# Searching one expert's threshold first, and the other three beside its products

## The diff under test

- Expert 0 is searched for alone, in six rounds of 5 bits with 32 lanes (128 partitions hold four groups of 32). Its threshold stands on every partition, so it is compared with the probabilities without a transpose, and flags, prefix and slots are made for 16 columns instead of 64.
- The four-expert search (ten rounds of 3 bits) stays, with its flags and slots, for experts 1 to 3. Its steps are placed by hand between expert 0's work on VectorE; its TensorE operations stand between expert 0's products.
- h's high part is made by ScalarE, after Gelu, instead of by VectorE.
- `WARM` is 4 instead of 9. Expert 0's loops over blocks are written out; the weight magnitudes of W2, the gathers and the scatters of expert 0 are reordered; small matrices are filled earlier or between the rounds.

```diff
+DIGIT0 = 5
+LANES0 = 1 << DIGIT0
+ROUNDS0 = 6
-WARM = 9
+WARM = 4
+AFTER_UP = {5: 3, 7: 4, 10: 5, 12: 6, 15: 7}
 # TensorE
-            for r in range(ROUNDS):
+            for r in range(ROUNDS0):
                 pe.wait_ge(b_spot, r + 1)
-                nc.tensor.matmul(ps[:, PC, 0:LANES], group16[:, :], spot[:, :], start=True, stop=True).then_inc(b_lane_n, 1)
+                nc.tensor.matmul(ps[:, PC, 0:LANES0], add16[:, :], spot[:, :], start=True, stop=True).then_inc(b_lane_n, 1)
...
-            pe.wait_ge(b_thr, 1)
-            nc.tensor.transpose(ps[:, PW, 0:P], base[:, 0:1].bitcast(F32).to_broadcast([P, P]), ident).then_inc(b_thrall, 1)
...
-            nc.tensor.matmul(ps[:, PF, 0:2 * E * TT], tri16[:, :], f, start=True, stop=True).then_inc(b_prefix, 1)
-            nc.tensor.matmul(ps[:, PG, 0:2 * E * TT], ones16[:, :], f, start=True, stop=True).then_inc(b_prefix, 1)
+            nc.tensor.matmul(ps[:, PG, 0:2 * TT], ones16[:, :], flags[:, :, 0, :], start=True, stop=True).then_inc(b_prefix, 1)
+            nc.tensor.matmul(ps[:, PF, 0:2 * TT], less16[:, :], flags[:, :, 0, :], start=True, stop=True).then_inc(b_prefix, 1)
+
+            def others_round(r):
+
+                pe.wait_ge(g_spot, r + 1)
+                nc.tensor.matmul(ps[:, bank_of(r), 0:LANES], group16[:, :], g_spot_t[:, :], start=True, stop=True).then_inc(g_lane_n, 1)
...
             def first_tokens():
 
+                others_round(0)
                 pe.wait_ge(c_w1hi, START + CT)
-                top_everywhere(2, 1, PC)
                 keep_warm(WARM)
+                others_round(1)
                 pe.wait_ge(b_taken, 2)
...
+            def first_up():
+
+                for b in range(HB, HT):
...
+                    if b in AFTER_UP:
+                        others_round(AFTER_UP[b])
...
-            up_product(0, 1)
-            next_expert(0)
+            first_up()
+            down_block(0, 0, {6: lambda: others_round(8), 13: lambda: others_round(9)})
+            others_threshold()
+            down_block(0, 1, {2: others_prefix})
+            next_list(0)
+            down_block(0, 2)
+            down_block(0, 3, {5: lambda: tokens(1, range(CT))})
 # ScalarE, gelu_and_w2
-                        nc.scalar.activation(w2_hi[:, bass.ds(at, 1), :].rearrange("p a d -> p (a d)"),
-                                             w2_raw[:, bass.ds(at, 1), :].rearrange("p a d -> p (a d)"),
-                                             ACT.Copy, scale=down[:, 1:2]).then_inc(c_w2hi, 1)
...
                         nc.scalar.activation(h_f[:, q, :], ps[:, PH[q], :], ACT.Gelu,
                                              scale=up[:, 0:1]).then_inc(c_gelu, 1)
+                        act.wait_ge(c_gelu, START + e * HT + at + 1)
+                        nc.scalar.activation(h_hi[:, bass.ds(at, 1), :].rearrange("p a d -> p (a d)"), h_f[:, q, :],
+                                             ACT.Copy, scale=h_down[:, 0:1]).then_inc(c_hhi, 1)
+                        act.wait_ge(c_down, START + 2 * e + 2)
+                        nc.scalar.activation(w2_hi[:, bass.ds(at, 1), :].rearrange("p a d -> p (a d)"),
+                                             w2_raw[:, bass.ds(at, 1), :].rearrange("p a d -> p (a d)"),
+                                             ACT.Copy, scale=down[:, 1:2]).then_inc(c_w2hi, 1)
 # VectorE
+            dve.wait_ge(b_thr, 1)
+            least = base[:, 0:1].bitcast(F32)
+            nc.vector.tensor_scalar(flags[:, 0, 0, :], prob[:, :, 0], least, None, ALU.is_gt).then_inc(b_flags, 1)
...
             slots(0)
             take_list(0)
+            others_count(0)
+            h_scales(0)
+            others_step(0)
+            others_count(1)
+            others_step(1)
+            others_count(2)
+            first_lows(0, 1)
+            first_lows(2, 3)
+            w1_low(0, (0,))
...
+            others_count(3)
+            first_halves(0, 1)
+            w1_low(0, (2,))
+            others_step(3)
+            others_count(4)
+            first_halves(2, 3, 4, 5)
+            others_step(4)
...
+            others_count(9)
+            row_scale(0)
+            others_step(9)
+            others_flags()
+            take_y(0, 0)
+            others_places()
```

More of the change, by code:

```diff
@@ L67, in shift, with shift0 @@
     return DIGIT * (ROUNDS - 1 - r)
+def shift0(r):
+    return DIGIT0 * (ROUNDS0 - 1 - r)
 def tiles_of(g):
@@ L117, in constant_table @@
     lane = np.arange(P, dtype=np.int32)[:, None] % LANES
-    t[:, C_LANE:] = np.concatenate([lane << shift(r) for r in range(ROUNDS)], 1).astype(np.int32).view(np.float32)
+    t[:, C_LANE:C_ONE0] = np.concatenate([lane << shift(r) for r in range(ROUNDS)], 1).astype(np.int32).view(np.float32)
+    t[:, C_ONE0:C_LANE0] = np.tile(np.eye(LANES0), (P // LANES0, 1))
+    lane = np.arange(P, dtype=np.int32)[:, None] % LANES0
+    t[:, C_LANE0:] = np.concatenate([lane << shift0(r) for r in range(ROUNDS0)], 1).astype(np.int32).view(np.float32)
     return t
@@ L148, in program @@
         ones16 = sb("ones16", [P, P], BF16)
+        less16 = sb("less16", [P, P], BF16)
+        add16 = sb("add16", [P, P], F16)
+        ones_row = sb("ones_row", [P, 2 * TT])
         ones32 = sb("ones32", [P, P])
@@ L215, in program @@
         spent = h_f[:, :, :].rearrange("p a c -> p (a c)").bitcast(BF16).rearrange("p (a c) -> p a c", a=2)
+        beside = [at[0]]
         hot = part(arena, at, (TT, P), F16)
         assert at[0] <= 24 * 1024
+        counted = [beside[0]]
+        g_spread = part(arena, beside, (TT // Q * P,))
+        g_scratch = part(arena, beside, (TT // Q * P,), BF16)
+        assert beside[0] <= at[0]
+        g_tot = part(arena, counted, (2 * E * TT,))
+        g_inc = part(arena, counted, (2 * E * TT,))
+        g_pre = part(arena, counted, (2 * E * TT,))
         bn1 = sb("bn1", [P, TT, 6])
@@ L349, in program @@
         b_lanes = sem("lanes_filled")
+        b_prob = sem("probs_ready")
+        g_wide = sem("others_wide_probs_ready")
+        g_lanes = sem("others_lanes_filled")
+        g_copied = sem("others_lanes_copied")
+        g_cand = sem("others_cand_ready")
+        g_cnt = sem("others_count_ready")
+        g_spot = sem("others_counts_placed")
+        g_reached = sem("others_lanes_reached")
+        g_lane_n = sem("others_lanes_counted")
+        g_digit = sem("others_digit_ready")
+        g_base = sem("others_base_ready")
+        g_next = sem("others_next_base_ready")
+        g_thr = sem("others_threshold_ready")
+        g_thrall = sem("others_threshold_everywhere")
+        g_flags = sem("others_flags_ready")
+        g_prefix = sem("others_prefix_ready")
         b_cand = sem("cand_ready")
@@ L613, in _ @@
-            nc.tensor.transpose(ps[:, PW, 0:P], base[:, 0:1].bitcast(F32).to_broadcast([P, P]), ident).then_inc(b_thrall, 1)
-            pe.wait_ge(b_flags, START + 2)
-            f = flags[:, :, :, :].rearrange("p a e t -> p (a e t)")
-            nc.tensor.matmul(ps[:, PF, 0:2 * E * TT], tri16[:, :], f, start=True, stop=True).then_inc(b_prefix, 1)
-            nc.tensor.matmul(ps[:, PG, 0:2 * E * TT], ones16[:, :], f, start=True, stop=True).then_inc(b_prefix, 1)
+                if r == ROUNDS0 - 2:
+                    pe.wait_ge(g_wide, 1)
+                    for i in range(TT // Q):
+                        last = nc.tensor.transpose(ps[:, GS, i * P:(i + 1) * P], prob_w[:, i, :], ident)
+                    last.then_inc(g_lanes, 1)
@@ new lines, in others_threshold, with others_prefix @@
+            def others_threshold():
+                pe.wait_ge(g_thr, 1)
+                nc.tensor.transpose(ps[:, GW, 0:P], base[:, 1:2].bitcast(F32).to_broadcast([P, P]), ident).then_inc(g_thrall, 1)
+            def others_prefix():
+                pe.wait_ge(g_flags, 2)
+                f = flags[:, :, :, :].rearrange("p a e t -> p (a e t)")
+                nc.tensor.matmul(ps[:, GF, 0:2 * E * TT], tri16[:, :], f, start=True, stop=True).then_inc(g_prefix, 1)
+                nc.tensor.matmul(ps[:, GG, 0:2 * E * TT], ones16[:, :], f, start=True, stop=True).then_inc(g_prefix, 1)
@@ L700, in first_group, with up_product @@
                     last.then_inc(c_h, 1)
-            def up_product(e, first=0):
+            def first_up():
+                for b in range(HB, HT):
+                    q, n = b % HB, 0
+                    if q == 0:
+                        pe.wait_ge(c_w1lo, START + b // HB + 1)
+                    pe.wait_ge(c_gelu, START + b - HB + 1)
+                    for k in range(CT):
+                        for w, t in ((w1_hi, tok_hi), (w1_hi, tok_lo), (w1_lo, tok_hi)):
+                            last = nc.tensor.matmul(ps[:, PH[q], :], w[:, k, b * P:(b + 1) * P], t[:, k, :],
+                                                    start=n == 0, stop=n == 3 * CT - 1)
+                            n += 1
+                    last.then_inc(c_h, 1)
+                    if b in AFTER_UP:
+                        others_round(AFTER_UP[b])
```

(140 more changed lines are left out.)

174 lines of the change are left out of this document (93 added, 81 removed).

## What the kernel has to compute

```python
x = x + tanh(g_xattn) * wkv(time_decay, time_first, layernorm(x), ctx)      # 8 x 256 x 512
flat = layernorm(x).reshape(2048, 512)
logits = flat @ Wg + bg                                  # 4 experts
top_vals, top_idx = top_k(logits, 2); probs = softmax(only those two)
for i in range(4):
    score = where(expert i is one of the token's two, probs[:, i], -inf)
    sel_p, sel_idx = top_k(score, 512)                   # ties go to the lower index
    h = gelu(flat[sel_idx] @ W1[i])                      # 512 x 512 x 2048
    out = out.at[sel_idx].add(h @ W2[i] * sel_p)         # 512 x 2048 x 512
x = x + tanh(g_ffn) * out
```

## Where the time went without the edit

| | before |
| --- | --- |
| time of the runs, us | 487.35 |
| profiled execution, us | 487.14 |
| its span, us | 485.3 |
| TensorE busy, us (share) | 414.9 (85%) |
| VectorE busy, us (share) | 313.8 (65%) |
| ScalarE busy, us (share) | 263.7 (54%) |
| GpSimd busy, us (share) | 106.2 (22%) |
| mean granted TensorE clock | 0.952 |
| chain that ended last: PE, DVE | 73%, 19% |

### Its profile

One profiled execution on the slowest core, in us unless ns is written; L12 is line 12 of the kernel. 1 busy time (PEld: TensorE's weight loads), 2 busy tenths in 40 slices (PEclk: granted clock), 3 DMA queues, 4 the chain that ended last, 5 costly groups with the idle time before them and its releaser, 6 DMA issues.

```text
span 485.3 us, 7222 instructions
## 1 busy us (share of the span) xinstructions
PE 414.9 (85%) x2032; PEld 200.9 (41%) x2032; DVE 313.8 (65%) x601; ACT 263.7 (54%) x411; POOL 106.2 (22%) x122
## 2 busy tenths in 40 slices
PE   2586877710399999999999999999999999999992
PEld 2343343310174444444444444444444444444440
DVE  7999999988659994374797156379715637770000
ACT  6578888998227546942554793254479325440000
POOL 0777756601120004121000502100050210001111
PEclk9999998955599999999999999999999999999997
DMA  7894120599025307557000926600092310000211
GB/s 258 334 360 161 43 88 1 187 345 355 22 66 198 150 0 279 176 155 257 0 1 15 384 59 211 200 0 0 14 382 58 43 23 0 0 0 5 40 23 22
DMA packets 23126, 59.62 MB, mean 123 GB/s; under 512 B 1280, under 2 KB 1408, under 8 KB 21056
## 3 DMA queue, kind: packets, MB, share of 16 engines
q1 hardware_dynamic: 19008, 50.15, 27.7%
q0 software_dynamic: 3664, 8.65, 8.6%
q10 hardware_dynamic: 432, 0.54, 0.3%
HBM read 46.76 MB, written 12.58 MB: 122 GB/s over the span
## 4 chain that ended last, share of the span: by engine, by line
PE 73%; DVE 19%; issue 4%; ACT 1%; POOL 1%; DMA 1%; DVEq 0%; POOLq 0%
PE ps L732 34%; PE ps L717 32%; DVE arena L1164 6%; DVE arena L1183 2%; PE ps L678 2%; DVE arena L1194 2%; DVE arena L1422 2%; DVE bn L1149 1%; PE ps L649 1%; PE ps L655 1%; DMA small<-in_scalars 1%; DVE arena L1477 0%; DVE arena L1171 0%; PE ps L670 0%; PE ps L609 0%
## 5 line engine op out<-in xcount | busy, mean ns | idle before, releaser
L732 PE MATMUL ps<-arena 128*128 128x512 f16 x768 | 167.4, 379 | 0.0
L717 PE MATMUL ps<-arena,early 128*128 128x512 f16 x720 | 156.1, 379 | 0.0
L732 PEld LDWEIGHTS ps<-arena 128*128 128x128 f16 x768 | 74.9, 98 | 88.6
L717 PEld LDWEIGHTS ps<-arena,early 128*128 x720 | 70.5, 98 | 84.9
L954 ACT ACTIVATE arena<-ps,up 128x512 f32<-128x512 f32 x64 | 44.0, 687 | 82.1 <-PE ps L717 74.4
L1548 DVE TENSOR_SCALAR arena<-ps,yscale 128x512 f32<-128x512 f32 x16 | 12.0, 750 | 77.7 <-PE ps L732 57.4
L949 ACT ACTIVATE arena<-rows,down x64 | 45.6, 712 | 30.1 <-PE ps L732 30.1
L1107 POOL DMA_INDIRECT result<-arena,idx x16 | 26.0, 1625 | 158.2 <-DVE arena L1548 156.7
L1533 DVE SCALAR_TENSOR_TENSOR arena<-arena,h_down 128x512 f32 x64 | 48.1, 752 | 9.6 <-DVE arena L1531 0.8
L1508 DVE SCALAR_TENSOR_TENSOR early<-w_raw,down,early 128x2048 f16<-128x2048 f32 x16 | 36.8, 2345 | 22.3 <-ACT early L912 22.3
L1528 DVE SCALAR_TENSOR_TENSOR arena<-rows,down,arena x64 | 47.8, 747 | 1.6 <-ACT arena L949 1.5
(11 more groups left out here) (184 smaller groups left out, 386.9 us busy)
## 6 DMA issues: line engine op xcount, KB each, us to landing
w_raw<-in_L_ffn_W SPq DMA_DIRECT2D x4, 4096.0 KB, 13.7
rows<-in_L_ffn_W SPq DMA_DIRECT2D x3, 4096.0 KB, 16.5
rows<-in_L_ffn_W SPq DMA_DIRECT2D x4, 1024.0 KB, 11.2
result<-rows SPq DMA_DIRECT2D x3, 1024.0 KB, 6.8
early<-in_ctx SPq DMA_DIRECT2D x2, 1024.0 KB, 6.6
rows<-in_x SPq DMA_DIRECT2D x2, 1024.0 KB, 11.6
xn_table<-arena SPq DMA_DIRECT2D x4, 512.0 KB, 5.4
xn_table<-arena SPq DMA_DIRECT2D x2, 1024.0 KB, 5.9
```

The costliest lines, as they stand in the source:

```text
L717: last = nc.tensor.matmul(ps[:, PH[q], :], w[:, k, at], t[:, k, :], start=n == 0, stop=n == 3 * CT - 1)
L732: last = nc.tensor.matmul(ps[:, PY[s % 2], :], h[:, t, s * P:(s + 1) * P], w[:, t, :], start=t == 0 and n == 0, stop=t == HT - 1 and n == 2)
```

## On the chip

The edit saved 1.7% of the run time.

| | before | changed |
| --- | --- | --- |
| time, median of five runs, us | 487.35 (486.91 to 487.68) | 478.91 (478.16 to 479.90) |
| profiled execution, us | 487.14 | 478.91 |
| its span, us | 485.3 | 477.1 |
| PE / DVE / ACT busy, us | 414.9 / 313.8 / 263.7 | 414.5 / 293.1 / 310.1 |

The ratio is 0.983, 95% interval 0.982 to 0.9841: 8.4 us less, 1.7%. TensorE does the same work (414.9 and 414.5 us busy) in a shorter span; h's high parts, 31.0 us of VectorE's time before, are now 46.2 us of ScalarE's.

What follows compares the result with a forecast made beforehand. The prediction took one dependent chain, VectorE with short TensorE answers, to bound the kernel up to expert 0's first product, with TensorE full behind it. 487.35 - 10.4 + 1.2 + 1.5 + 0.3 = 479.9 us, between 477.0 and 483.5.

Steps and rivals of the forecast that it cites:

- TensorE is full behind the search, so a shorter chain shortens the kernel: From search to expert 0's first product one dependent VectorE chain binds; behind it TensorE is busy 10.00 of 10.00 us.
- Four rounds less, 8.1 us: In expert 0's search, six rounds at about 12.4 us replace ten of 2.05 us each: 8.1 us less.
- No transposed threshold, 0.5 us: After the search rounds, the transposed threshold (121.81 to 122.38) goes: 0.5 us less.
- flags to slots at a quarter of the width, 1.8 us: From flags to slots, 3.99 us become an estimated 2.2, at quarter width with two steps fewer: 1.8 us less.
- The search starts where it did: Start of the search rounds, 101.28 us before; the prediction gave no term for a different start.
- Nothing happens to the tokens' gather: Between slots and first product; the prediction named a gap before the tokens but gave no term for the gather's length.
- First products at the low clock, 1.5 us: With four useless products instead of nine and a gap before the tokens, first real products run partly at low clock: 1.5 us.
- Some 13 small operations of the others' search in the full stage, 1.2 us: Some 13 small TensorE operations of the others' search now stand in the full stage, adding about 1.2 us.
- VectorE keeps up, a stall of 0.3 us at most: Beside expert 0's products VectorE gains 16 us, loses 7.7 us; about 2 us slack, stall at most 0.3 us.
- ScalarE has room: Beside the up products ScalarE, busy 5.03 of 10 us, has room for h's high parts.
- the way in which I had said the change could fail: VectorE falls behind, in-order TensorE stops at the others' rounds and halves: about 488.5 us; chance of slower 0.05.

## Review

### Why the prediction came out near, and which steps missed

The main cause of the 8.4 us is the number of dependent rounds ahead of expert 0's first product. With expert 0 still searched for alone but in ten rounds of 3 bits, all else as in the change, the kernel took 487.21 us, the time of before (ratio 0.9999, 0.9989 to 1.0008); with six rounds of 5 bits it took 478.91. What the rest of the change gained and what it lost all but cancel: 3.14 against 2.95 us in the pair of profiles compared.

- *TensorE is full behind the search, so a shorter chain shortens the kernel.* Right: the changed kernel starts its fifth up block 8.91 us earlier and ends 8.4 us earlier, and the stages of experts 1 and 2 last 85.03 us in both.
- *Four rounds less, 8.1 us.* Right: 8.20 us; a round of 32 lanes took 2.06 us where one of 8 took 2.05.
- *No transposed threshold, 0.5 us; flags to slots at a quarter of the width, 1.8 us.* Right: 0.53 and 1.72 us.
- *The search starts where it did.* This stood in the sum unsaid, and missed: in the two profiles compared, the first comparison came 0.89 us earlier. Part of that is scatter. The code of before reached it at 101.28 and 100.71 us in two profiles, that of the change at 100.30 to 100.66 us in five; the means are 0.5 us apart. In the kernel before, four fills and casts of small matrices stood ahead of the recurrence's last quotient, from 91.36 to 92.01 us, and the change moved them. The quotient itself took 0.86 and 0.87 us with the code of before, and between 0.43 and 0.81 us in the five profiles with that of the change; why it varies was not tried.
- *Nothing happens to the tokens' gather.* Also unsaid, and missed: the list is there 11.3 us sooner, while W2 is still being loaded. From the gather's first issue to the first transpose 5.12 us passed, and 4.36 in another profile of the same code. It was 3.60 with ten rounds and 3.58 in the kernel before with h's high part by ScalarE, where W2 had landed, and 3.66 with W2's last half held back until the first tokens had landed. How much of it the kernel feels stays open: with ten rounds the shorter gather was made up for by a clock that rose later.
- *First products at the low clock, 1.5 us.* The mechanism was right and the size near: with nine products without a use instead of four, and the granted clock full from 126 us instead of 129, the kernel took 477.60 us, 1.3 less than the change. From the gather's first issue to the fifth up block 18.57 us passed instead of 19.94; 0.93 of these 1.37 us are in the 16 first products. The time of before, 17.52 us, did not come back: 1.05 us more were lost there, and for them the sum had no term. 0.14 of them are in the first group, the others ahead of the first product, beside W2's load.
- *Some 13 small operations of the others' search in the full stage, 1.2 us.* Mis-sized: ten of the 13 stand behind the fifth up block, and from there to expert 1 the changed kernel lost 0.52 us in all, at most 0.05 each where the sum had 0.09.
- *VectorE keeps up, a stall of 0.3 us at most.* Right, and the 0.3 us of the sum did not come: no stop of TensorE in expert 0's full stage, with VectorE 97% busy from 160 to 170 us. How near it was is seen when h's high part goes back to VectorE: 484.64 us, with TensorE waiting 1.8, 1.9 and 0.3 us for the others' counts. That was the way in which I had said the change could fail. The 488.5 us that I gave for it were 0.5 more than its own terms make (487.35 - 10.4 + 1.2 + 1.5 + 8.3 = 487.95).
- *ScalarE has room.* Right: it made the high parts at 721 ns each and TensorE did not wait. The same move alone in the kernel before gave 487.37 us beside 487.28.

The account by start times is 0.89 + 8.20 + 0.53 + 1.72 - 1.36 - 1.07 - 0.52 = 8.39 us, for one pair of profiles. The 1.36 and 1.07 us, from the list's row numbers to the fifth up block, are the 1.37 us of the dropped products and 1.06 us that the sum did not have. So the two terms that were left out (0.89 gained, 1.06 lost) cancel but for 0.2, and three that were priced too high (0.7 us for the small operations, 0.3 for the stall, 0.1 for the clock) bring the forecast of 479.9 us 1.0 above the 478.91 measured. That the two cancel was luck: the sum came out nearer than its parts deserve.

### What to carry to other kernels

When a chain of dependent small steps stands ahead of a stage that fills TensorE, count the hops: cut the work down to what the first consumer needs, spend the freed width on fewer rounds, and put the rest beside the full stage, after counting whether the engine that does it has the time there; an off-path relief that is worth nothing alone can be what pays for it. What is made earlier then meets other traffic and a colder engine, so transfers and products that only fill time have to be placed again: here the five dropped fillers cost 1.3 us. A load must not be held back without looking at which in-order queue will wait for it: with W2's last half held back until the first tokens had landed the kernel took 481.80 us, 2.9 more than the change, because ScalarE's copies of the tokens stood behind its work on W2. And steps of half a microsecond are compared over several profiles, for two executions of the same code differed by that much here.

### What the runs showed of the hardware

- The same gather of the tokens took 5.12 and 4.36 us to its first use beside a load of 342 and 373 GB/s (120 to 121 us), and 3.58 to 3.66 us in three kernels without it, though its four issues on GpSimd took 1.01 to 1.02 us each in all of these runs.
- A count over 32 lanes instead of 8 is nearly free: VectorE's operation on the counts took 0.19 instead of 0.17 us, TensorE's sum 0.21 instead of 0.19 us, and the round 2.06 instead of 2.05.
- TensorE's clock rose at about 135 us in the kernel before, during transposes after nine products without a pause (0.92 of full speed in the window from 135 to 136 us); in a second profile of that code it was full from 133 us. With ten rounds TensorE paused after four of them, and the clock stayed at 0.50 through eight transposes and most of 16 products, until about 138 us (0.83 from 138 to 139). The gaps between them were 0.28, 0.65, 0.30 and 0.34 us.
- A wait of TensorE from 131.8 to 135.0 us (W2's last half held back) left it at 0.50 from 136 to 139 us; two of 1.8 and 1.9 us (h's high part on VectorE) left it at 1.00.
